# First expert weights converted in quarters in the prologue and in halves in the first layer's steps

**Profiler page.** One profiled execution on the slowest core, in us unless ns is written; L12 is line 12 of the kernel. 1 busy time (PEld: TensorE's weight loads), 2 busy tenths in 40 slices (PEclk: granted clock), 3 DMA queues, 4 the chain that ended last, 5 costly groups with the idle time before them and its releaser, 6 DMA issues.

```text
span 616.0 us, 12573 instructions
## 1 busy us (share of the span) xinstructions
PE 441.5 (72%) x4035; PEld 288.4 (47%) x4036; DVE 404.9 (66%) x1084; ACT 314.6 (51%) x784; POOL 269.1 (44%) x324
## 2 busy tenths in 40 slices
PE   7786876696667887669857655446039999999930
PEld 3522343244444455335545443224038788878810
DVE  4969447447698678996478887834825556556537
ACT  1402421275277994468758676732307665566510
POOL 7000000147267675656569799991601122122212
PEclk9958899599786999869975656555559999999975
DMA  9332100172003322000029000001555666666433
GB/s 252 85 88 59 39 3 1 34 179 72 25 1 140 111 97 69 1 2 3 2 66 341 4 17 18 13 23 41 199 206 201 224 245 246 224 227 239 163 103 128
DMA packets 34681, 64.52 MB, mean 105 GB/s; under 512 B 4788, under 2 KB 27140, under 8 KB 31300
## 3 DMA queue, kind: packets, MB, share of 16 engines
q1 hardware_dynamic: 31384, 57.70, 28.6%
q0 software_dynamic: 1872, 5.13, 2.3%
q10 hardware_dynamic: 1380, 1.12, 0.6%
HBM read 30.49 MB, written 9.20 MB: 64 GB/s over the span
## 4 chain that ended last, share of the span: by engine, by line
PE 39%; DVE 23%; POOL 11%; ACT 10%; DMA 7%; issue 7%; SPq 2%; ACTq 1%; POOLq 0%; DVEq 0%
PE ps L1613 8%; POOL work L625 7%; DVE w L940 6%; PE ps L1388 5%; PE ps L1626 5%; ACT w L725 3%; PE ps L1628 2%; DVE work L1027 2%; POOL grv L622 2%; PE ps L1406 2%; PE ps L1462 2%; DVE work L1034 2%; ACT work L741 2%; POOL x_rows L614 1%; PE ps L1366 1%
## 5 line engine op out<-in xcount | busy, mean ns | idle before, releaser
L625 POOL TENSOR_SCALAR work<-work,grv 128x256 f32<-128x256 f32 x128 | 141.1, 1113 | 6.3
L940 DVE TENSOR_REDUCE w<-ps 128x2 f32<-128x512 f32 (+1 forms) x96 | 63.5, 687 | 38.6 <-PE ps L1322 33.4
L622 POOL TENSOR_TENSOR grv<-psums,mone 128x2 f32<-128x2 f32 x64 | 53.3, 833 | 65.2 <-ACT work L741 64.9
L1462 PE MATMUL ps<-ident,work 128*128 128x128 f32 x256 | 54.2, 350 | 38.4 <-POOL work L625 34.2
L858 ACT ACTIVATE work<-ps,b1T 128x128 f32<-128x128 f32 x184 | 52.3, 366 | 44.5 <-PE ps L1613 44.1
L1027 DVE SCALAR_TENSOR_TENSOR work<-ps,sself,work 128x256 f32<-128x256 f32 x128 | 55.6, 475 | 26.9 <-ACT work L735 26.6
L725 ACT ACTIVATE w<-ps 128x512 f32<-128x512 f32 x96 | 54.0, 604 | 36.2 <-PE ps L1361 25.8
L750 ACT ACTIVATE work<-ps 128x512 f32<-128x512 f32 x64 | 38.4, 600 | 57.9 <-PE ps L1462 57.7
L741 ACT ACTIVATE work<-work,mx 128x256 f32<-128x256 f32 x128 | 63.8, 505 | 5.3 <-DVE mx L1034 5.3
L1462 PEld LDWEIGHTS ps<-ident,work 128*128 128x128 f32 x256 | 39.1, 181 | 50.5 <-POOL work L625 41.6
L1213 DVE TENSOR_TENSOR work<-work 128x512 f16<-128x512 f32 x46 | 31.8, 692 | 46.1 <-ACT work L863 46.0
(11 more groups left out here) (197 smaller groups left out, 908.5 us busy)
## 6 DMA issues: line engine op xcount, KB each, us to landing
w<-in_w SPq DMA_DIRECT2D x14, 1024.0 KB, 6.9
KS<-w SPq DMA_DIRECT2D x12, 1024.0 KB
work<-w SPq DMA_DIRECT2D x11, 1024.0 KB, 4.6
work<-x_rows SPq DMA_DIRECT2D x23, 129.0 KB, 2.1
work<-in_w SPq DMA_DIRECT2D x2, 1024.0 KB, 7.0
w<-y_rows SPq DMA_DIRECT2D x8, 256.0 KB, 4.6
q_parts<-w SPq DMA_DIRECT2D x8, 192.0 KB, 2.9
w<-q_parts SPq DMA_DIRECT2D x8, 192.0 KB
```

The source lines that it names most:

```text
L622: nc.gpsimd.tensor_tensor(grv[:, n % 2, :], psums[:, n % RING, :], mone[:, :], ALU.pow).then_inc(recip_ready, 1)
L625: ins = nc.gpsimd.tensor_scalar(es[:, n % RING, i, :], es[:, n % RING, i, :], grv[:, n % 2, i:i + 1], None, ALU.mult)
L940: nc.vector.tensor_reduce(o, ps[:, s_bank(b, k), :].rearrange("p (h j) -> p h j", h=w), AX.X, ALU.max, negate=True).then_inc(s_free, 1)
L1462: ins = nc.tensor.transpose(ps[:, pb_bank("p", n), c0:c0 + 128], es[:, n % RING, i, 128 * jt:128 * jt + 128], ident[:, :])
```

**Old kernel.**

| quantity | value |
|---|---|
| time, median of 3 runs | 614.76 us (614.13 to 615.5) |
| the profiled execution: time, span | 618.16 us, 616.0 us |
| busy: PE, PEld | 441.5 us (72%), 288.4 us (47%) |
| busy: DVE, ACT, POOL | 404.9 us (66%), 314.6 us (51%), 269.1 us (44%) |
| chain that ended last, by engine | PE 39%, DVE 23%, POOL 11%, ACT 10%, DMA 7%, issue 7% |

**Task.**

```python
x = layernorm(x + causal_attention(x))       # 32 query heads, 8 key heads, width 8, rotary positions
x = layernorm(x + graph_attention(ctx, x))   # two layers of 8 heads per graph; x is the adjacency, 256 x 256
x = layernorm(x + mixture_of_experts(x))     # 8 experts, the best 2 of each token
# an expert: gelu(x @ w1[e] + b1[e]) @ w2[e] + b2[e], w1[e] 256 x 1024, w2[e] 1024 x 256
```

**Patch.** Splitting starts in the prologue. Experts 0 to 2 are split in quarters of 512 columns, one after a unit: ScalarE's after units 6 to 13 and 18 to 21 of batch 0's exponentials, VectorE's after units 2 to 9 and 18 to 21 of batch 1's maxima. Experts 3 to 7 are split in halves of 1024 columns in steps 1 to 13 on ScalarE, and two steps later on VectorE. The loads of experts 0 to 4 are issued ahead of the copies of batch 1's maxima (`max_rows(1)`), those of 5 to 7 among the transfers behind it. Both semaphores count quarters.

```diff
-W1_STEP = {11: 0, 13: 1, 15: 2, 17: 3, 19: 4, 21: 5, 27: 6, 29: 7}
+W1_STEP = {1: (3, 0), 2: (3, 1), 3: (4, 0), 4: (4, 1), 5: (5, 0), 6: (5, 1), 9: (6, 0), 10: (6, 1), 12: (7, 0), 13: (7, 1)}
+W1_HIGH = {**{6 + i: (i // 4, i % 4) for i in range(8)}, **{18 + i: (2, i) for i in range(4)}}
+W1_LOW = {**{2 + i: (i // 4, i % 4) for i in range(8)}, **{18 + i: (2, i) for i in range(4)}}
...
+        def w1_part(rows, n, of):
+
+            return rows[:, 2 * n // of:2 * n // of + max(1, 2 // of), 1024 * n * 2 // of % 1024:1024 * n * 2 // of % 1024 + min(1024, 2048 // of)]
...
             def w1_load(e):
-                wait(sp, w1_split, e - 1)
+                wait(sp, w1_split, 4 * (e - 1))
                 sp.dma_start(w1raw[:, e % 2], w1_rows[e]).then_inc(w1_in[e % 2], 16)
...
+            for e in range(5):
+                w1_load(e)
             max_rows(1)
             stacks(2)
-            w1_load(0)
-            w1_load(1)
+            w1_load(5)
             x_load(2)
+            w1_load(6)
             stacks(3)
+            w1_load(7)
             x_load(3)
             max_rows(2)
-            for e in range(2, E):
-                w1_load(e)
             max_rows(3)
...
-                nc.scalar.activation(W1[:, e, :, 0, :], w1raw[:, e % 2], ACT.Copy, scale=UP).then_inc(w1_high, 1)
+                nc.scalar.activation(w1_part(W1[:, e, :, 0, :], n, of), w1_part(w1raw[:, e % 2], n, of), ACT.Copy, scale=UP
+                                     ).then_inc(w1_high, 4 // of)
...
             for g in range(HKV):
-                exps(0, g)
+                for u in range(SLOTS):
+                    exps(0, g, [u])
+                    if SLOTS * g + u in W1_HIGH:
+                        high_w1(*W1_HIGH[SLOTS * g + u], 4)
                 if g == 5:
                     copy_feat(0)
...
+            def low_w1(e, n, of):
+                dve.wait_ge(w1_high, 4 * e + (n + 1) * (4 // of))
+                nc.vector.scalar_tensor_tensor(out=w1_part(W1[:, e, :, 1, :], n, of), in0=w1_part(w1raw[:, e % 2], n, of), scalar=UP,
+                                               in1=w1_part(W1[:, e, :, 0, :], n, of), op0=ALU.mult, op1=ALU.subtract
+                                               ).then_inc(w1_split, 4 // of)
...
-            for g in range(2):
-                maxima(1, g)
-            normalise(0, 0)
-            sn_parts(0)
-            for g in range(2, HKV):
-                maxima(1, g)
+            for g in range(HKV):
+                for u in range(SLOTS):
+                    maxima(1, g, [u])
+                    if SLOTS * g + u in W1_LOW:
+                        low_w1(*W1_LOW[SLOTS * g + u], 4)
+                if g == 1:
+                    normalise(0, 0)
+                    sn_parts(0)
                 if g == 5:
                     n_turned(0)
```

More of the change, by code:

```diff
@@ L751, in pt_copy, with high_w1 @@
                     "p (h j i) -> p h j i", h=2, j=2), ACT.Copy).then_inc(pt_copied, 1)
-            def high_w1(e):
-                if e == 0:
+            def high_w1(e, n, of):
+                if e == 0 and n == 0:
                     for c in range(B):
@@ L762, in high_w1 @@
                 act.wait_ge(w1_in[e % 2], 16 * (e // 2 + 1))
-                nc.scalar.activation(W1[:, e, :, 0, :], w1raw[:, e % 2], ACT.Copy, scale=UP).then_inc(w1_high, 1)
+                nc.scalar.activation(w1_part(W1[:, e, :, 0, :], n, of), w1_part(w1raw[:, e % 2], n, of), ACT.Copy, scale=UP
+                                     ).then_inc(w1_high, 4 // of)
             def high_w2(e):
                 act.wait_ge(w2_in[e], 16)
-                act.wait_ge(w1_split, E)
+                act.wait_ge(w1_split, 4 * E)
                 if 2 <= e < E:
@@ L795, in steps @@
                     if k in W1_STEP:
-                        high_w1(W1_STEP[k])
+                        high_w1(*W1_STEP[k], 2)
                     if k in W2_STEP:
@@ L1079, in steps @@
                     if k - LOW_AFTER in W1_STEP:
-                        low_w1(W1_STEP[k - LOW_AFTER])
+                        low_w1(*W1_STEP[k - LOW_AFTER], 2)
                     if k - LOW_AFTER in W2_STEP:
@@ L1639, in step @@
                 mm2(n - 1, 1 - par, e_before)
-            pe.wait_ge(w1_split, E)
+            pe.wait_ge(w1_split, 4 * E)
             pe.wait_ge(w2_low, E)
```

**Effect.** The edit cost 0.89% of the run time.

The changed kernel takes 620.23 us (median of 4, 618.76 to 623.35) beside 614.44 us for the kernel before on the same occasions. The ratio is 1.0089 with a 95% interval of 1.0058 to 1.0119: slower by about 5.5 us (5.8 us between the medians), where 1.2 us less was forecast.

A forecast was written before the change was run, and what follows sets the result against it. A chain through TensorE's attention products and VectorE's maxima sets the prologue's end; ScalarE bounds 200 to 232 us. Gain 9 us minus cost 7.8 us gives 1.2 us less, 613.5 from 614.76 us, range 608.5 to 619.

The forecast's parts named there:

- Seven VectorE quarters on the chain: Prologue: three quarters between the second group's maxima and the normalisation cost 1.7 us, four between the last maxima 2.3 us.
- The other prologue quarters fall in idle time.: Prologue: the quarters other than VectorE's seven on the chain fall in idle time; no cost was charged for them.
- its rival case: ScalarE stalls on loads in prologue and step 5; only 5 us return against 9 us cost, near 619 us; slower: 0.38.
- The halves in steps 1 to 13: Attention steps: VectorE's four halves in steps 5 to 8 cost 2.3 us, ScalarE's in steps 1 to 6 cost 1.5 us.
- a wait for expert 5's weights: Early steps: a short ScalarE wait, as that load starts only after expert 3's last half; within the 1.5 us.
- Moving the whole conversions out of the later steps: Attention steps: eight whole conversions removed, gaining 5 us in ScalarE's full stretch and 4 us from two VectorE conversions on the chain.
- TensorE became a limit beside ScalarE: From 200 to 232 us: TensorE comes next with 12.06 and 14.30 us busy, so at most 5.6 us can come back.

**Why the prediction was wrong.**

The cause of the loss is the prologue, where the new work, expert weights converted in quarters of 128 x 512 elements, stood in front of work that TensorE waits for. With ScalarE's first eight quarters moved three units later and seven VectorE quarters moved behind the normalisations, and nothing else but one load's place changed, the kernel took 610.56 us instead of 620.23: 9.7 us went, more than the whole loss of 5.8 us. The prediction charged the prologue with 4.0 us, and this is the term that failed: it put ScalarE's quarters at nothing, and left out the lower TensorE clock behind a longer wait.

The traces show where it was lost, beside the kernel before. From the second group of attention products to the maxima ahead of the first VectorE quarter on the chain it was 5.0 us (67.03 to 83.69 us, where before had 69.02 to 80.67); from there to the products behind the first normalisation 1.7 us (to 89.65, before to 84.92); from there to the last normalisation 4.2 us (to 117.27, before to 108.38), in which the slow products and the last four VectorE quarters lie.

- Seven VectorE quarters on the chain were to cost 4.0 us, 0.57 us each. They stood exactly where it was said, and each took 0.60 us from start to start. But the three ahead of the first normalisation also made TensorE's wait there 3.09 us instead of 1.38, and the 32 products behind it then ran in 2.79 us instead of 1.51. Moving the seven alone, with one load issued later for it, gave back 4.3 us (620.23 to 615.89).
- "The other prologue quarters fall in idle time." This step is wrong, and it is the larger miss. ScalarE is idle there on average, but it runs in order: its first quarter waited 2.9 us for a load issued at 63.31 us, and the exponentials behind it waited too, and with them TensorE. The group of products that followed took 2.79 us instead of 1.51. With ScalarE's first eight quarters three units later the kernel took 616.81 us, 3.4 us less. The prediction had put a prologue stall on loads into its rival case instead of into the sum. The size could have been estimated from the trace before: SyncE was free for the first load at 64.3 us, the profile's page gives such a 1 MB load 6.9 us (median of 14), so the weights would be there at about 71.2 us, while the exponential ahead of the first quarter ended at 68.4 us. That is a wait of about 2.8 us.
- The halves in steps 1 to 13 of the graph attention's 64 steps were to cost 3.8 us more. The delay behind the kernel before grew by 3.4 us from the first to the fifteenth step (8.4 to 11.8 us). That is near the forecast, but it had grown by 2.3 us at the fourteenth step and by about 1 us at the sixteenth, so the size is known only roughly. One part of it, a wait for expert 5's weights, did not show: ScalarE waits for a load of the experts' first weights only once, for the 2.9 us.
- Moving the whole conversions out of the later steps was to gain 9 us. The delay fell by 9.0 us from the fifteenth to the last step (11.8 to 2.8 us), of which 7.0 us by the thirty-first. Of the other 2.0 us, 1.8 fall between the forty-eighth and forty-ninth step, where no conversion of the first weights stands; that part is not shown to be the change's. TensorE became a limit beside ScalarE, as was said. A run that split five experts in halves in the first steps and left three whole at late steps took 615.72 us, no different from before, with two 2.20 us VectorE conversions still on its chain. Between the twenty-first and thirty-second step it lost 1.3 us on the kernel before, where the changed kernel gained 3.6. So the gain there came with the last whole conversions; how much of it is VectorE's and how much ScalarE's was not separated.

Cost and gain of the steps were thus about right on balance: the prediction's net without any prologue cost, 3.8 - 9 = -5.2 us, compares with 5.6 us that the delay fell from the first to the last step (3.6 us by the thirty-first), and with 4 us gained over before (ratio 0.9936, 0.9913 to 0.9960) once the prologue's quarters were moved.

The two moves alone give 3.4 and 4.3 us and together 9.7; with intervals of 1.2 to 1.9 us to either side on each kernel's time, it is open whether the excess is real. Nor was the share of the lower clock measured by itself: the trace shows 1.28 us for each of two groups of products, and shorter matmuls around them were slow too.

TensorE's granted clock at the groups of 1.51 us was 1.00, which is 2.4 GHz, and at the groups of 2.79 us 0.50, which is 1.2 GHz. The Trainium skill, page "TensorE: Matmul & The Clock Gate", section "HAM oscillation — how this bites in real kernels", describes a kernel in which each wait for the next data puts TensorE back to the lower clock, so that the products behind it start slow. This trace agrees at the two places where waits grew, with 2.79 us, and the products were back at 1.51 us where an experiment took the longer wait away; behind the wait of 1.38 us they had stayed at 1.51. The Trainium skill's page "PSUM — Partial Sum Buffer", section "Engine vs sequencer instructions", calls ScalarE's queue a strict FIFO; the trace agrees, in that the next exponential started at 69.89 us, right behind the quarter that had waited 2.9 us.

**What to carry to other kernels.**

Idle time of an in-order engine is no free place for new work: ask of each piece what stands behind it on that engine, who waits for that, and whether the piece's own data are there; putting the same seven VectorE quarters behind the instruction that TensorE waits for, instead of in front of it, was worth 4.3 us here. Where a wait of TensorE gets longer, add the products that then run at half the clock to the price, 1.28 us for 32 of them here. And when some pieces of a kind are moved off a limit, see whether those that stay are the ones on the chain: with three of eight whole conversions left, two of them on the chain, nothing was gained here.

**What was not expected of the hardware.**

Splitting an instruction cost almost nothing: a VectorE quarter took 0.60 us from start to start against 2.28 us for the whole, and with ScalarE's eight conversions cut into 22 pieces its busy time rose by 0.9 us from 314.6. A wait of 1.38 us left TensorE's following group at 1.51 us, in the kernel before and three others, and one of 3.09 us brought it to 2.79 us, in the changed kernel and one other; 1.7 us more of one wait thus cost about 1.3 us more behind it.
